# Attention over sorted edges: the weighing at the end of its position, sums and scatter products one position earlier

## The edit

The three lags of the sum move: weighing from 9 to 8 (the position of the subtraction), the sum from 10 to 9, with ScalarE's exponential and TensorE's scatter product from 11 to 10. Within VectorE's position the weighing moves from behind the first of the four sums to the very end. The rescaling of the accumulator and the load of the tile numbers move from position 1 to position 0 of a round, ScalarE's factor for it from position 2 to 1.

```diff
-    SUBTRACT, WEIGH, ADD = 8, 9, 10
-    PEAK, SCATTER = 9, 11
-    KEEP, EXP = 3, 11
+    SUBTRACT, WEIGH, ADD = 8, 8, 9
+    PEAK, SCATTER = 9, 10
+    KEEP, EXP = 3, 10
...
                 def position(r, b, q):
-                    if q == 2:
+                    if q == 1:
                         factors(r - 2)
...
                     add(ra, qa, 0)
-                    weigh(*back(r, b, q, WEIGH))
                     if q == 2:
                         moved(late, other, 0)
                     add(ra, qa, 1)
...
                     add(ra, qa, 3)
                     if q == 0:
                         scan(late, other)
+                        rescale(r - 2)
+
+                        load_round(dve, add_regs, r, 1 - ADD)
                     if q == 1:
                         tails(late, 2)
-                        rescale(r - 2)
-
-                        load_round(dve, add_regs, r, 2 - ADD)
                     if q == 2:
                         moved(late, other, 4)
+                    weigh(*back(r, b, q, WEIGH))
```

## The computation

```python
# graph transformer, per layer
a = (kw * q_i).sum(-1) * pri[:, etype].T / SQRT_D
amax = jax.ops.segment_max(a, dst, num_segments=n)
ex = jnp.exp(a - amax[dst])
den = jax.ops.segment_sum(ex, dst, num_segments=n)
alpha = ex / (den[dst] + 1e-16)
m = rel_apply(v_j, etype, Wmsg)
agg = jax.ops.segment_sum(alpha[..., None] * m, dst, num_segments=n)
...
# GAT
e = jax.nn.leaky_relu(s_src[src] + s_dst[dst], NEG_SLOPE)
m = jax.ops.segment_max(e, dst, num_segments=n_nodes)
w = jnp.exp(e - m[dst])
denom = jax.ops.segment_sum(w, dst, num_segments=n_nodes)
out = jax.ops.segment_sum(alpha[:, :, None] * h[src], dst, num_segments=n_nodes)
```

## Baseline

| what | value |
|---|---|
| median of three runs | 5465.73 us |
| the profiled execution's own time / its span | 5457.64 / 5455.8 us |
| busy: TensorE, VectorE, ScalarE, GpSimd | 71%, 64%, 26%, 26% |
| gathers of the first relation loop | start 1687.7 us |
| gathers of the second relation loop | start 2619.5 us, last 3146.3 us |
| gathers of the last stage's attention loop | 4339.2 us to 4932.7 us |
| gather, mean of one, relation / last stage | 966 ns / 1125 ns |
| weighing, median of one, relation / last stage | 686 ns / 1221 ns |
| mean granted TensorE clock | 0.787 of full speed |

### Profiler output for the unedited kernel

How to read it: one execution, slowest core, us unless ns; L and a number is a source line. 1 busy time by engine, 2 the same in 40 slices (tenths; PEclk the granted TensorE clock), 3 DMA queues, 4 the chain that set the end, 5 groups by cost and what they waited for, 6 DMA issues and landing times. The chain is left out here.

```text
span 5455.8 us, 80566 instructions
## 1 busy us (share of the span) xinstructions
PE 3849.6 (71%) x20241; PEld 2390.5 (44%) x20242; DVE 3501.6 (64%) x6694; ACT 1414.4 (26%) x3187; POOL 1397.6 (26%) x1359
## 2 busy tenths in 40 slices
PE   2678588877696766669567664858999467773576
PEld 0335343333343655434456542434444345542465
DVE  8987976665564777665477756760110456667798
ACT  2530000111012333112233312320110245552355
POOL 0420000000004777100677700000000177771000
PEclk7985599998897676779676777979999766776777
DMA  0000400112226666203666614956556255552441
GB/s 5 0 0 6 196 12 36 56 77 84 72 85 225 182 184 183 52 13 137 203 183 185 182 22 133 320 163 249 196 210 241 66 166 161 158 160 58 146 121 48
DMA packets 339207, 678.53 MB, mean 124 GB/s; under 512 B 49532, under 2 KB 239997, under 8 KB 316541
## 3 DMA queue, kind: packets, MB, share of 16 engines
q1 hardware_dynamic: 279165, 512.31, 27.6%
q0 software_dynamic: 59904, 164.51, 11.2%
HBM read 509.90 MB, written 166.75 MB: 124 GB/s over the span
## 5 line engine op out<-in xcount | busy, mean ns | idle before, releaser
L1037 POOL DMA_INDIRECT g_e_got<-relation_table,g_e_idx x832 | 804.0, 966 | 722.8 <-issue 689.3
L1037 POOL DMA_INDIRECT ga_e_got<-gat_table,ga_e_idx x416 | 468.0, 1125 | 1318.4 <-ACT ga_e_idx L957 1192.3
L1704 PE MATMUL psum<-adj_hot_s,adj_hot_d 128*128 128x512 f16 (+1 forms) x2912 | 620.5, 376 | 137.1 <-issue 85.8
L1137 PE MATMUL psum<-g_e_wtd,g_e_hot 128*128 128x136 f32 x1664 | 538.1, 427 | 95.8 <-DVE g_e_wtd L1295 89.9
L1704 PEld LDWEIGHTS psum<-adj_hot_s,adj_hot_d 128*128 128x128 f16 x2912 | 276.7, 102 | 481.5 <-issue 155.7
L1137 PE MATMUL psum<-ga_e_wtd,ga_e_hot 128*128 128x260 f32 x832 | 387.6, 595 | 117.5 <-DVE ga_e_wtd L1295 117.2
L1687 DVE TENSOR_SCALAR adj_hot_s<-adj_wide,adj_node 128x3200 f16<-128x3200 f16 x416 | 435.7, 1047 | 0.0
L1137 PEld LDWEIGHTS psum<-g_e_wtd,g_e_hot 128*128 128x128 f32 x1664 | 370.6, 279 | 121.0 <-DVE g_acc L1308 57.5
L1089 PE MATMUL psum<-g_q,g_e_hot_q 128*128 x2496 | 379.6, 276 | 61.9 <-DVE g_e_prod L1176 42.5
L1958 PE MATMUL psum<-ggn_adj_buf,ggn_M 128*128 128x512 f32 (+1 forms) x1050 | 403.7, 547 | 2.5 <-PEq L653 2.5
L1089 PEld LDWEIGHTS psum<-g_q,g_e_hot_q 128*128 128x128 bf16 x2496 | 285.8, 126 | 118.5 <-issue 67.6
(11 more groups left out here) (477 smaller groups left out, 7116.5 us busy)
## 6 DMA issues: line engine op xcount, KB each, us to landing
ggn_adj_buf<-adjacency_t SPq DMA_DIRECT2D x75, 1600.0 KB, 7.3
relation_table<-g_p_out SPq DMA_DIRECT2D x50, 1024.0 KB, 3.9
adjacency<-adj_cum SPq DMA_DIRECT2D x25, 1600.0 KB, 5.2
gd_ring<-adjacency_t SPq DMA_DIRECT2D x125, 320.0 KB, 3.0
g_e_hot_q<-by_dst_gather SPq DMA_DIRECT2D x208, 128.0 KB, 2.6
g_e_hot<-by_dst_scatter SPq DMA_DIRECT2D x52, 512.0 KB, 4.3
g_e_hot_p<-by_dst_gather SPq DMA_DIRECT2D x208, 128.0 KB
nb_cum<-adjacency SPq DMA_DIRECT2D x25, 1024.0 KB
```

Source lines behind the costliest of these rows:

```text
L1037: pool.indirect_dma_start(got[:, q, u, :], None, table[:, :], bass.IndirectOffsetOnAxis(ap=idx[:, q, u:u + 1], axis=0)).then_inc(s_got[q], 16)
L1137: pe.matmul(k.psum[:, SUM_BANK + u, 0:FW], hot[:, b, q * GRP + u, :], wtd[:, q, u, :], start=True, stop=True).then_inc(s_sum[u], 1)
L1704: last = pe.matmul(k.psum[:, b, 0:n], hot_d[:, q, :], hot_s[:, q, at:at + n], start=False, stop=False, skip_group_check=True)
```

## Expected

GpSimd's gathers were taken to set the pace in the loops. Shorter drains (-10 us) and a serial chain in the last stage (+15 us) gave about 5 us more: 5471 us, within 5435 to 5512.

## On the chip

The kernel now needs 6.3% more time.

| | before | after |
|---|---|---|
| median of four runs | 5461.3 us | 5808.0 us |
| ratio after to before, 95% interval | | 1.0633 (1.0609 to 1.0658) |
| span of the profiled execution | 5455.8 us | 5807.0 us |
| mean granted TensorE clock, whole span | 0.787 | 0.749 |

What follows compares the result with a forecast made beforehand.

Steps and rivals of the forecast that it cites:

- the relation loops' chain stays just under 5.0 us a position: Relation loops: four scatter products, a sum and the weighing in series stay just under 5.0 us, keeping the gathers' pace.
- the last stage's position goes from 5.7 to 5.8 us: Last stage's attention loop: the serial chain outlasts the gathers' 5.7 us; about 5.8, some 15 us more over 104 positions.
- the mix of clocks: Last stage: 55 to 60% of positions at the low clock, mean 5.5 us before a scan and a rescale.
- the forecast's slow and fast position: Last stage's serial chain per position: 6.3 us at the low clock, about 4.2 us at the high clock.
- one position of each drain goes and saves 10 us: Loop ends: one position less, about 3 us in each relation loop and about 4 us in the last.
- The stretched gathers: Last stage: gathers starting just after a weighing begins take 1.93 us instead of 0.95, costing 0.8 us a position.
- The 5420 us that the forecast gave for this case: Whole kernel, if half the gathers' stretching and the shorter drain are saved; faster by over 0.3% had chance 0.25.

## Review

### Why the prediction was wrong

The prediction was 5471 us, 5 us more than the median then known; the kernel became 347 us slower (5808.0 against 5461.3).

**The main cause.** Every engine works through a loop in positions of four tiles. With the weighing at the end of VectorE's position, TensorE can't begin the four scatter products before that position is over, and VectorE needs their results in its next position: the two engines take turns where they ran side by side. Moving the weighing alone, with every lag as before, gave 5817.4 us, the whole loss; undoing that move alone gave 5450.6 us. The loss has two parts. TensorE's program has the running maximum's products (to rows, to columns, to nodes) behind the four scatter products, so VectorE in the relation loops stood up to 3.0 us a round for the sixteen products to nodes and up to 1.3 us for those to columns (3.2 and 2.0 in the last stage); issuing them ahead of the scatter products brought the time down to 5573.2 us, 235 of the 347 us. The other 112 us are the chain of the four scatter products, the fourth sum, once a round the scan, the rescaling and the load of the tile numbers, and the weighing, at a lower clock than before; with the weighing one sum earlier as well, ahead of all of these but the products, the time was 5421.7 us. How much of the 112 us is the clock and how much each of the terms was not separated.

**The step that the relation loops' chain stays just under 5.0 us a position, so that they keep the gathers' pace, failed.** They went from 5.14 to 5.88 us a position, about 84 us in each. The sum of four scatter products, a sum and the weighing had no term for the running maximum's products, though they stand in the same TensorE program behind the product that now comes late. With these moved ahead the loops took 5.21 us, close to the sum. The Trainium skill, "PSUM — Partial Sum Buffer", section "Engine vs sequencer instructions", states that matmuls start and complete in program order; this trace agrees: the sixteen products to nodes, whose input VectorE had finished at 1910.19 us, begin at 1914.49, behind the fourth scatter product at 1913.61 and its queries.

**The step that the last stage's position goes from 5.7 to 5.8 us had the right chain, with terms missing and one mis-sized.** It went to 7.40 us. With the running maximum's products out of the way it was 6.64 us; those products, which the sum did not have, are the other 0.76. The mis-sized term is the mix of clocks. I took 55 to 60% of the positions as slow, and in that kernel the granted clock was 0.56 of full speed between 4750 and 4950 us, where the kernel before had 0.70 between 4750 and 4900: at levels of 1.2 and 2.4 GHz that is 88% of the time at the low one instead of 60%. With 2.1 us between the forecast's slow and fast position that is, as an estimate, 0.6 of the 0.84 us between 5.8 and 6.64. Part of the rest is the handing over between the engines, which the sum left out: a plain position at the low clock took 6.45 us instead of 6.3, with 0.13 and 0.14 us between one engine's end and the other's start. The scan, the rescaling and the load of the tile numbers made one position in four 1.2 us longer there, 0.3 us a position, as much as the forecast had for a scan and a rescale. The forecast's own sum was also loose: 5.8 less 5.7 us over 104 positions is 10 us, where it wrote 15.

**The step that one position of each drain goes and saves 10 us failed.** A drain is what follows a loop's last gathers. From the last product to the last sum the three drains took 35.3, 35.1 and 46.5 us before and 41.8, 42.0 and 59.0 after, since each position of a drain is longer by the same chain. Even with the weighing put back behind the first sum they took 36.2, 35.8 and 43.3 us: a position fewer, and in those that remain a wait for the exponential, of 0.28 us each in the relation loops.

**The stretched gathers, named as the way to a faster kernel, were a true cost that the change could not collect.** In the last stage they did become shorter (1125 to 1004 ns on average, 50.3 us in sum), but GpSimd then waited for others. Where GpSimd stayed the bound, with the weighing ahead of the fourth sum, the gathers of that loop were 41.8 us shorter in sum and the loop 42.8 us. The price given for it, half of 0.8 us a position over 104 positions, is 41.6 us. That it meets the measured one so well is in part luck: which gathers are stretched depends on when the weighings fall, and with the weighing put back behind the first sum the gathers of that loop were 25.2 us shorter, but those of the two relation loops 14.8 and 13.3 us longer. The 5420 us that the forecast gave for this case does not follow from its terms either (5465.7 less 41.6 and 10 is 5414), so that this other kernel took 5421.7 us bears out the mechanism and not the figure.

**The factor moved earlier on ScalarE** was no cause: with it back in its old position the kernel took 5807.9 us.

### What to carry to other kernels

When a producer moves to the end of one engine's position and its consumer's result is needed at the start of the next, add up the whole turn around both engines, with everything that stands behind the consumer in its in-order program, and not only the instructions that carry the data. Ask which other results the first engine waits for come from that queue: work that depends on nothing late should be issued ahead of what does. And where an engine is the bound because another disturbs it, a change of order can pay, but only as long as it leaves that engine the bound.

### What the runs showed of the hardware

- An undisturbed gather occupies GpSimd for 0.95 us. One that begins inside a VectorE multiplication with two operands in SBUF ends 0.82 us after that multiplication, wherever inside it began: in the last stage before the change this is so for all 82 gathers over 1.2 us, which began 0.06 to 0.79 us behind the start of a multiplication of 1.22 us and took 1.24 to 1.98 us. After the change 42 gathers took over 1.2 us. A multiplication with one operand in PSUM did not do this: 87 gathers began inside such a one of 0.69 us in the relation loops before the change, 0.1 us or more behind its start, and none took over 0.95. The Trainium skill, "SBUF — State Buffer", section "SBUF: two separate sides", states that VectorE and GpSimd share one pair of ports, held as an exclusive lock for a whole instruction by whichever starts first, by VectorE also where it reads two SBUF inputs and GpSimd reads SBUF. The trace agrees where the multiplication came first. Where the gather came first it shows no blocking: of 23 multiplications of the last stage that began inside a gather, none took over 1.22 us.
- The granted clock of TensorE was lower in the kernels whose weighing ends the position. In the first relation loop, 1800 to 2200 us, TensorE was busy 281.1 us at a clock of 0.68 before, and 258.8 us at 0.62 after. Its busy time alone does not tell the clock: with the running maximum's products issued first it was busy 288.4 us in that stretch, more than before, at 0.64. The columns are us, busy TensorE, weight loads, VectorE, ScalarE, GpSimd, clock, DMA share and GB/s; the first row is of before, the second of after:

```profile
1800.00:2200.00 400.00, 281.09 (x2231) 240.93 (x2230) 304.82 (x1001) 141.97 (x370) 304.33 (x315) 0.68 0.62 184
```

```profile
1800.00:2200.00 400.00, 258.81 (x1909) 230.19 (x1908) 265.25 (x855) 122.46 (x321) 270.01 (x269) 0.62 0.54 156
```

So the chain went with longer products as well as with waits: the scatter product's records in the last stage, two to a product, took 689 ns on average, after 595. That the waits are what lowered the clock was not shown, and what the clock alone is worth in these loops was not separated from the chain.
